# Row statistics of the second layer norm computed where the residual is made, and kept in SBUF

## What was changed

The statistics of `x1` are taken by DVE from `xres` in the attention phase (`residual_stats`), one sequence behind, between `transpose_blocks(7)` and `rope_part(1)`. For the last sequence they come at the end. POOL turns them into scale and shift (`residual_shift`) after `norm_rstd` and before `rope_sum(1)`, and writes them into `shift2`, an SBUF table of 16 x 3 values per row that both phases see. In the second phase DVE's `norm2_stats` is gone, and POOL's `norm2` only copies the two values of the sequence. The load of `xres` waits for the statistics too.

```diff
...
@@ -191,6 +198,7 @@
                         sp.wait_ge(qkT_ps, 3 * c + 3)
                     else:
                         sp.wait_ge(x1_out, 16 * b)
+                        sp.wait_ge(xst_step, 4 * b)
                     sp.wait_ge(const_in, 48)
                     sp.dma_start(xres[:], x[b]).then_inc(xres_in, 16)
                 if project:
@@ -491,6 +499,18 @@
                     hs = slice(g * GROUP, (g + 1) * GROUP)
                     nc.vector.reciprocal(rl[:, hs], lsum[:, hs]).then_inc(rl_done, 1)
 
+                def residual_stats(n):
+                    dve.wait_ge(x1_done, 2 * n + 2)
+                    for i in range(2):
+                        nc.vector.bn_stats(xst[:, i, :], xres[:, i * HALF:(i + 1) * HALF]).then_inc(xst_step, 1)
+                    dve.wait_ge(xst_step, 4 * n + 2)
+                    if not isinstance(n, int) or n > 0:
+                        dve.wait_ge(shift_step, 2 * n)
+                    nc.vector.memset(pause[:], 0.0)
+                    nc.vector.bn_aggr(xmv[:], xst[:, :, :]).then_inc(xst_step, 1)
+                    dve.wait_ge(xst_step, 4 * n + 3)
+                    nc.vector.tensor_scalar(xve[:], xmv[:, 1:2], LN_EPS, None, ALU.add).then_inc(xst_step, 1)
+
                 def transpose_blocks(g):
                     dve.wait_ge(p_done, 8 * b + g + 1)
                     flat = prob(g).rearrange("p j k -> p (j k)")
@@ -523,6 +543,8 @@
                         norm_stats()
                     transpose_blocks(6)
                     transpose_blocks(7)
+                    if not first:
+                        residual_stats(b - 1)
                     if project:
                         rope_part(1)
                     attend_out(0)
@@ -557,16 +579,28 @@
                 if project:
                     row_reciprocal(b + 1, 2)
 
+                if attend and not project:
+                    residual_stats(b)
+
             dve.wait_ge(const_in, 48)
             iterations(dve, body)
 
         @block.gpsimd
         def _(pool):
             nc.gpsimd.memset(mhalf[:], -0.5).then_inc(mhalf_set, 1)
-            pool.wait_ge(mhalf_set, 1)
+            nc.gpsimd.memset(minus[:], -1.0).then_inc(mhalf_set, 1)
+            pool.wait_ge(mhalf_set, 2)
 
             def body(b, attend, project, norm, first=False):
                 c = b + 1
+
+                def residual_shift(n):
+                    pool.wait_ge(xst_step, 4 * n + 4)
+                    nc.gpsimd.tensor_tensor(shift2[:, n, 1:2], xve[:], mhalf[:], ALU.pow).then_inc(xr_done, 1)
+                    pool.wait_ge(xr_done, n + 1)
+                    nc.gpsimd.tensor_tensor(shift2[:, n, 2:3], xmv[:, 0:1], shift2[:, n, 1:2], ALU.mult).then_inc(shift_step, 1)
+                    pool.wait_ge(shift_step, 2 * n + 1)
+                    nc.gpsimd.tensor_tensor(shift2[:, n, 0:1], shift2[:, n, 2:3], minus[:], ALU.mult).then_inc(shift_step, 1)
 
                 def norm_rstd():
                     pool.wait_ge(stat_step, 4 * (b + 2) + 4)
@@ -589,9 +623,13 @@
                             rope_sum(0)
                     if norm:
                         norm_rstd()
+                    if not first:
+                        residual_shift(b - 1)
                 if project:
                     for i in range(1 if attend else 0, 3):
                         rope_sum(i)
+                if attend and not project:
+                    residual_shift(b)
                 if norm and not attend:
                     norm_rstd()
 
@@ -691,7 +729,7 @@
     return chain.iteration((k - BASES[n] - 2) % 6 + 1)
 
 
-def autocorrelation_phase(nc, x1, ctx_in, ident, dft, w24, base, wb, facts, early, rows):
+def autocorrelation_phase(nc, x1, shift2, ctx_in, ident, dft, w24, base, wb, facts, early, rows):
 
 
 
...
@@ -997,10 +1031,11 @@
                 nc.scalar.activation(c_hi[par][:], cin[:], ACT.Copy).then_inc(chi_done, 1)
 
             def normalise(n):
-                act.wait_ge(nb2_step, 2 * (n + 1))
+                act.wait_ge(nb2_done, n + 1)
+                act.wait_ge(x_in, 16 * (n + 1))
                 if later(n, 0):
                     act.wait_ge(xnl_done, n)
-                nc.scalar.activation(xn[:], xin[:], ACT.Identity, bias=nb2[:, 1:2], scale=rstd2[:]).then_inc(xn_done, 1)
+                nc.scalar.activation(xn[:], xin[:], ACT.Identity, bias=nb2[:, 0:1], scale=nb2[:, 1:2]).then_inc(xn_done, 1)
                 act.wait_ge(xn_done, n + 1)
                 if later(n, 0):
                     act.wait_ge(q_ps, n)
@@ -1082,17 +1117,6 @@
             nc.vector.tensor_tensor(fwd_lo[:, :, :], mats[:, 0:4, :], fwd_hi[:, :, :].bitcast(F32),
                                     ALU.subtract).then_inc(fwd_lo_done, 1)
 
-            def norm2_stats(n):
-                dve.wait_ge(x_in, 16 * (n + 1))
-                for i in range(2):
-                    nc.vector.bn_stats(st2[:, i, :], xin[:, i * HALF:(i + 1) * HALF]).then_inc(n2_step, 1)
-                dve.wait_ge(n2_step, 4 * n + 2)
-                nc.vector.memset(pause[:, 2:3], 0.0)
-                nc.vector.bn_aggr(mv2[:], st2[:, :, :]).then_inc(n2_step, 1)
-                dve.wait_ge(n2_step, 4 * n + 3)
-                nc.vector.tensor_scalar(ve2[:], mv2[:, 1:2], LN_EPS, None, ALU.add).then_inc(n2_step, 1)
-
-            norm2_stats(0)
             issued = [0]
 
             def sink(to, most=1000):
@@ -1189,8 +1213,6 @@
                             up_to(b, 1)
                 if far:
                     products()
-                if ahead:
-                    norm2_stats(b + 2)
                 if near:
 
                     for i in range(KD):
@@ -1272,12 +1294,9 @@
 
             def norm2(n):
 
-                pool.wait_ge(n2_step, 4 * n + 4)
-                TT(rstd2[:], ve2[:], mhalf, ALU.pow).then_inc(rstd2_done, 1)
-                pool.wait_ge(rstd2_done, n + 1)
-                TT(nb2[:, 0:1], mv2[:, 0:1], rstd2[:], ALU.mult).then_inc(nb2_step, 1)
-                pool.wait_ge(nb2_step, 2 * n + 1)
-                TT(nb2[:, 1:2], nb2[:, 0:1], minus, ALU.mult).then_inc(nb2_step, 1)
+                if later(n, 0):
+                    pool.wait_ge(xn_done, n)
+                TT(nb2[:], shift2[:, n, 0:2], one.to_broadcast([P, 2]), ALU.mult).then_inc(nb2_done, 1)
 
             def split_normalised(n):
                 pool.wait_ge(xnh_done, n + 1)
...
```

More of the change, by code:

```diff
@@ L43, with attention_phase @@
 AX = mybir.AxisListType
-def attention_phase(nc, x, wq, wk, wv, wo, ident, causal, rope, x1):
+def attention_phase(nc, x, wq, wk, wv, wo, ident, causal, rope, x1, shift2):
     wo_v = wo.rearrange("(G s j d) n -> G s d j n", G=2, s=STRIPS, j=GROUP)
@@ L79, in attention_phase @@
         pause = sb("pause", [P, 1], F32)
+        xst = sb("xst", [P, 2, 6], F32)
+        xmv = sb("xmv", [P, 2], F32)
+        xve = sb("xve", [P, 1], F32)
+        minus = sb("minus", [P, 1], F32)
         negm = sb("negm", [P, NH], F32)
@@ L142, in attention_phase @@
         x1_done = sem("x1_done")
+        xst_step = sem("xst_step")
+        xr_done = sem("xr_done")
+        shift_step = sem("shift_step")
         block = ctx.enter_context(nc.Block())
@@ L743, in autocorrelation_phase @@
         xpT = sb("xpT", [P, 2, T])
[L744 to L747, removed]
         st3 = sb("st3", [P, 2, 6])
@@ L777, in autocorrelation_phase @@
         row_out = [sem(f"row_out{i}") for i in range(2)]
-        n2_step = sem("n2_step"); rstd2_done = sem("rstd2_done"); nb2_step = sem("nb2_step"); xn_done = sem("xn_done")
+        nb2_done = sem("nb2_done"); xn_done = sem("xn_done")
         xnh_done = sem("xnh_done"); xnl_done = sem("xnl_done")
@@ L1681, in build @@
     rows = nc.dram_tensor("rows", [B, T, ROW], F32).ap()
-    attention_phase(nc, x, wq, wk, wv, wo, ident, causal, rope, x1)
     with ExitStack() as kept:
+        shift2 = kept.enter_context(nc.sbuf_tensor("shift2", [P, B, 3], F32))
+        attention_phase(nc, x, wq, wk, wv, wo, ident, causal, rope, x1, shift2)
         facts = kept.enter_context(nc.sbuf_tensor("facts", [P, B, FACTS], F32))
@@ L1686, in build @@
         early = Chain(nc, kept, "early", facts[:, 0:EARLY, 0:NS * NS], early_h)
-        autocorrelation_phase(nc, x1, ctx, ident, dft, w24, base, wb, facts, early, rows)
+        autocorrelation_phase(nc, x1, shift2, ctx, ident, dft, w24, base, wb, facts, early, rows)
         mixing_phase(nc, rows, facts, early, gate, ident, out)
```

## What the kernel has to compute

```python
x = x + attention(layernorm(x), Wq, Wk, Wv, Wo)          # x: (16, 128, 1024), here "x1" is this sum
x = x + autocorrelation(layernorm(x), ctx, ctx)          # this layernorm is "the second normalisation"
x = x + ffn(layernorm(x), W_res, W_pre, W_post, ...)     # 4-stream mixing, Sinkhorn with 50 iterations

def layernorm(x, eps=1e-5):
    m, v = mean(x, -1), var(x, -1)
    return (x - m) / sqrt(v + eps)
```

## The kernel as it stood

| | before |
|---|---|
| median of 3 runs | 1370.2 us (1369.1 to 1370.73) |
| the profiled execution, its own time | 1372.38 us |
| span of the profiled execution | 1370.5 us, mean granted clock 0.917 |

### Its profile

The page is one execution under the profiler, slowest core; times in us unless marked ns, Lnnn a source line. Parts: engine busy times, 40 slices in busy tenths (PEclk is TensorE's granted clock), DMA queues, the critical chain, the costliest instruction groups (busy, mean ns, idle before and its releaser), DMA issues. The chain is left out here.

```text
span 1370.5 us, 24326 instructions
## 1 busy us (share of the span) xinstructions
PE 1130.3 (82%) x8176; PEld 847.3 (62%) x8176; DVE 1057.1 (77%) x3103; ACT 571.6 (42%) x1630; POOL 440.4 (32%) x556
## 2 busy tenths in 40 slices
PE   5779999999999999985599899998888886087183
PEld 4557777777777787764466666665565553066172
DVE  5676777777666676653488878888998976999998
ACT  3534444444444444442455555565444531311100
POOL 0313333333333333331333333333233210063094
PEclk9889999999999999996799999999889987588696
DMA  9311011111111111101311122111111210622012
GB/s 288 77 37 39 32 50 52 52 52 52 52 52 52 52 52 52 38 31 66 114 47 66 66 85 110 66 66 66 66 66 66 75 60 19 251 69 80 20 62 92
DMA packets 30958, 95.52 MB, mean 70 GB/s; under 512 B 4016, under 2 KB 10160, under 8 KB 30896
## 3 DMA queue, kind: packets, MB, share of 16 engines
q1 hardware_dynamic: 30896, 94.76, 20.0%
HBM read 64.34 MB, written 27.26 MB: 67 GB/s over the span
## 5 line engine op out<-in xcount | busy, mean ns | idle before, releaser
L585 POOL TENSOR_TENSOR prob_G<-prob_G,rl 128x512 f32<-128x512 f32 x96 | 99.9, 1041 | 289.8 <-DVE rl L492 289.8
L239 PE MATMUL ps_qkv<-w_hi,xT_hi 128*128 128x512 f32 x384 | 156.6, 408 | 21.3 <-DVE prob_G L497 9.2
L375 ACT ACTIVATE prob_G<-prob_G,negm 128x128 f32<-128x128 f32 x384 | 148.9, 389 | 59.3 <-DVE negm L435 59.3
L240 PE MATMUL ps_qkv<-w_lo,xT_hi 128*128 128x512 f32 x384 | 150.9, 393 | 0.0
L241 PE MATMUL ps_qkv<-w_hi,xT_lo 128*128 128x512 f32 x384 | 150.9, 393 | 0.0
L460 DVE TENSOR_TENSOR xT_lo<-ps_t,xT_hi 128x512 fp32r<-128x512 f32 x32 | 22.1, 692 | 125.8 <-ACT xT_hi L415 125.8
L901 PE MATMUL pair<-c_tw,c_mats 128*128 128x512 f32 x256 | 116.4, 598 | 1.6 <-DVE c_tw L1136 1.6
L313 PE MATMUL ps_qkv<-wo_hi,aT_hi 128*128 128x512 f32 x256 | 110.0, 430 | 0.0
L314 PE MATMUL ps_qkv<-wo_lo,aT_hi 128*128 128x512 f32 x256 | 102.6, 401 | 0.0
L315 PE MATMUL ps_qkv<-wo_hi,aT_lo 128*128 128x512 f32 x256 | 102.5, 400 | 0.0
L239 PEld LDWEIGHTS ps_qkv<-w_hi,xT_hi 128*128 128x128 f32 x384 | 72.9, 190 | 47.2 <-issue 24.5
(11 more groups left out here) (201 smaller groups left out, 2928.7 us busy)
## 6 DMA issues: line engine op xcount, KB each, us to landing
rows<-c_row SPq DMA_DIRECT2D x16, 640.0 KB, 3.6
xin<-in_x SPq DMA_DIRECT2D x16, 512.0 KB, 3.4
xres<-in_x SPq DMA_DIRECT2D x16, 512.0 KB, 5.0
x<-xres SPq DMA_DIRECT2D x16, 512.0 KB, 2.7
c_xin<-x SPq DMA_DIRECT2D x16, 512.0 KB, 5.5
c_cin<-in_ctx SPq DMA_DIRECT2D x16, 512.0 KB, 4.4
c_b_xres<-x SPq DMA_DIRECT2D x16, 512.0 KB, 5.9
m_late_row<-rows SPq DMA_DIRECT2D x10, 640.0 KB, 11.7
```

The lines of the kernel that those rows point to most:

```text
L239: nc.tensor.matmul(ps_qkv[:, n, :], xT_hi[:, k, :], w_hi[:, k, cols], start=k == 0, stop=False)
L240: nc.tensor.matmul(ps_qkv[:, n, :], xT_hi[:, k, :], w_lo[:, k, cols], start=False, stop=False)
L375: r = nc.scalar.activation(prob(g)[:, j, :], prob(g)[:, j, :], ACT.Exp, bias=negm[:, h:h + 1], accum_out=lsum[:, h:h + 1])
L585: nc.gpsimd.tensor_tensor(prob(g), prob(g), rl[:, g * GROUP:(g + 1) * GROUP].rearrange("p (j o) -> p j o", o=1).to_broadcast([P, GROUP, T] ...
```

## Expected

PE was taken to bound the attention phase, busy 49.4 of 50 us. The terms summed to 1370.2 + 18.5 - 10.5 = 1378.2 us; the prediction was 1378 us, with a range of 1372 to 1383.

## On the chip

New time over old: 1.0058, so slower.

| | before | after |
|---|---|---|
| median | 1370.5 us (1369.1 to 1370.9, 4 runs) | 1378.4 us (1377.6 to 1378.8, 4 runs) |
| ratio to before | | 1.0058, 95% interval 1.0045 to 1.0071 |
| the profiled execution, its own time | 1372.4 us | 1377.6 us |
| its span | 1370.5 us | 1375.8 us |

The profiled execution of the kernel before is a fifth one and lies 1.9 us above the median of the four.

The account below looks back on a forecast made before the run.

Parts of the forecast that it names:

- PE's stall in the attention phase: PE, waiting for `aT_lo` before its last projection part, stands about 1.3 us in 13 iterations; 1.6 us more in the last.
- The attention term: Attention phase: 13 x 1.3 = 17 us of PE waiting plus 1.6 in the last iteration, about +18.5 us.
- The gain of the second phase: Second phase: DVE loses 1.6 us of work per sequence, which saves about 10.5 us in all.
- The seven iterations without Sinkhorn steps: Second phase: DVE would wait for PE's logits instead, so they give only 7 x 0.3 = 2 us.
- The five iterations with Sinkhorn steps: Second phase: PE waits about 3 us for DVE each time, so the whole 1.6 us comes back, 8 us.
- An earlier start of the first normalisation: Second phase: the first normalisation starts 0.6 us earlier, counted in the gain of about 10.5 us.
- one way to the other side: Attention phase: PE's existing wait absorbs the stall, only the second phase's gain stays, 1360 us; faster by over 0.2% had 0.08.

Follow-up runs that it names:

- the attention part alone: Against the kernel before: statistics and table made in the attention phase, but the second phase still takes its own statistics and ignores the table; 1395.2 us, ratio 1.0172.

## Looking back

### Why the prediction was right in its sum, with two terms too small

The forecast was 1378 us and slower; measured were 1378.4 us. The direction and the cause were right. Two terms were too small, the cost by 4.4 us and the gain by 7.2 us, and the two misses cancel in part. By the two traces the change costs 5.2 us and not the 8 us forecast. The medians differ by 7.9 us, since the profiled execution of the kernel before was 1.9 us slower than its median and that of the changed kernel 0.7 us faster. That the sum, 1378.2 us, came out to within 0.2 us was therefore in part luck.

**The main cause is PE's stall in the attention phase.** The change puts DVE work ahead of `aT_lo`, for which PE waits before its last projection part. DVE had 0.43 us in hand. The forecast was a stall of 1.3 us in each of 13 iterations and 1.6 us in the last. The trace after shows stalls of 1.26 to 1.31 us in twelve of them and 1.42 us in the thirteenth, and an extra wait of 1.6 us in the last iteration (3.47 for 1.85). With the attention part alone the kernel took 1395.2 us, 24 more than the kernel before. With the whole change but `aT_lo` made ahead of the statistics it took 1355.1 us, 23 less than the changed kernel, while the same move in the kernel before changed nothing (1371.1 us both). So nearly all of the loss comes from the place of the work. The work itself is not quite free: in the better place the last store of the attention phase is still issued 6.4 us later than in a kernel with the same tiles and no statistics there.

**The attention term was mis-sized: 18.5 us forecast, 22.9 measured.** From store to store of `x1` an iteration takes 36.49 us before and 37.89 after, 1.40 more and not 1.3. Two of the 13 iterations take 39.4 to 39.5 us, 1.5 more each, at a granted clock of 0.96 instead of 1.00, a term that the forecast did not have. So 13 x 1.4 + 2 x 1.5 + 1.8 = 23 us.

The 1.40 is itself the difference of two sizes that the forecast missed. These lines, of the kernel before and then of the changed one, hold the stretch from PE's earlier wait in an iteration to its first matmul after the last projection part:

```profile
332.79 0.49 PE L239 MATMUL ps_qkv<-w_hi,xT_hi 128*128 128x512 f32 x1 [0.64 <-DVE prob_G L497]
...
340.86 0.30 PE L266 MATMUL ps_s<-prob_G,v_rel 32*32 32x128 f32 x2
```

```profile
304.63 0.49 PE L247 MATMUL ps_qkv<-w_hi,xT_hi 128*128 128x512 f32 x1 [0.63 <-DVE prob_G L517]
...
314.28 0.30 PE L274 MATMUL ps_s<-prob_G,v_rel 32*32 32x128 f32 x2
```

It takes 8.07 us before and 9.65 after, 1.58 more. The moved operations take 1.8 us of DVE here, where 1.6 had been read from three like them, so that `aT_lo` is 1.8 us later. PE starts 1.46 us later than it would have, of which 1.29 count as idle, and its first matmul after the stall holds up the next by another 0.1 us (0.33 between their starts for 0.23). The rest of the iteration is 0.18 us shorter than before (28.23 for 28.41). It is as short in the kernel that takes no statistics at all, so that is no effect of the stall.

**The gain of the second phase was mis-sized: 10.5 us forecast, 17.7 measured.** It has two parts:

- The seven iterations without Sinkhorn steps were forecast to give 0.3 us each, since DVE would next wait for PE's logits. That wait came (0.96 us), and yet six of them give 0.7 to 0.75 each at the same clock (28.15 to 27.42, 28.27 to 27.55). The step that failed is that only the start of the gate steps (those that DVE takes from the logits to `xp`) was looked at. They start about 0.4 us sooner after the logits (0.04 us for 0.39 to 0.48), and are 0.3 to 0.4 us shorter by themselves (in one iteration 8.30 us for 8.68 up to PE's `xp` transposes). Before, POOL's `xn_lo` lay over them, and a tiny DVE operation ended only with it, after 0.47 to 0.56 us instead of 0.17. With the earlier start of the normalisation POOL is done before it. The seventh had a clock of 0.94 before (29.64 us), which makes their sum 6.2 us (199.6 to 193.4). The kernel before with only the `aT_lo` call moved has no such iteration and takes 198.4, so 5 us of the 6.2 are the steady part.
- The five iterations with Sinkhorn steps were forecast to give back the 1.6 us of DVE work in full, 8 us. They give 11.7 us (162.4 to 150.8). PE's idle time over the five fell by 7.7 us (22.4 to 14.7), near the 8 forecast. The term that was missing is PE's busy time, 3.9 us less (140.0 to 136.1) with the same matmuls. Where PE's stall for `xp` fell from 3.0 to 1.35 us, the clock stayed up more (1.00 for 0.94, 0.94 for 0.90). It isn't so in each iteration: where the stall fell from 4.9 to 2.8 us, the clock went from 0.93 to 0.90, and the gain was only 0.9 us. That the shorter stalls keep the clock up is read from these rows and was not run by itself. The 11.7 us as such repeats: three kernels with the statistics in the second phase take 162.4 to 163.1 us for the five, and three without them 150.8 each.

An earlier start of the first normalisation, forecast at 0.6 us, isn't seen: from the last store to the first `xp` transposes it is 85.2 us before and 85.6 after.

The forecast named one way to the other side: PE's stall would replace the wait that PE already has in the same iteration. It didn't happen. That wait is for the transposes of the first half, ahead of the new one, and is as long in all six traces (0.63 to 0.64 us, and 0.45 in the thirteenth iteration).

### What to carry to other kernels

Work that is moved to an engine with idle time costs little only if it stands behind whatever the limiting engine waits for next. An engine that is 65% busy can have no slack at one point of its order: here 0.43 us, for 1.8 us of work. Moving one call turned a loss of 0.6% into a gain of 1.2%, so look for the consumer that waits, and put its tile first. A stall on PE can cost more than its length: here 1.58 us for 1.29 us of idle time, and 1.5 us more where the clock fell. A stall that is shortened can give back more than its length in the same way.

### What the runs showed of the hardware

A stall of 1.3 us was at times followed by PE's lower clock level. This is the timeline of PE in the changed kernel in one of the two longer iterations:

```profile
236.07 0.50 PE L247 MATMUL ps_qkv<-w_hi,xT_hi 128*128 128x512 f32 x1 [1.29 <-DVE aT_lo L463]
236.40 0.39 PE L248 MATMUL ps_qkv<-w_lo,xT_hi 128*128 128x512 f32 x1
...
238.74 0.79 PE L321 MATMUL ps_qkv<-wo_hi,aT_hi 128*128 128x512 f32 x1
239.34 0.63 PE L322 MATMUL ps_qkv<-wo_lo,aT_hi 128*128 128x512 f32 x1
...
241.74 0.39 PE L322 MATMUL ps_qkv<-wo_lo,aT_hi 128*128 128x512 f32 x1
```

The matmuls of the same shape take 0.39 us, then 0.63, then 0.39 again, with starts 0.23 and 0.43 us apart. From 238.2 to 241.5 us the granted clock is 0.50, the lower of the two levels (1.2 and 2.4 GHz), and 1.00 before and after. Of 26 iterations with this stall in two traces 5 had a granted clock of 0.96. Of 52 in the four traces without it (the wait of 0.45 to 0.64 us is in all of them) none had. In which iterations it falls differs between the two traces (the 4th and 9th of one, the 2nd, 7th and 12th of the other). In the second phase, a stall of 3 us ahead of the `xp` transposes had them at 0.69 us, one of 1.35 us at 0.44. But another of 3 us, in the kernel before, had them at 0.44 too:

```profile
992.94 0.69 PE L920 MATMUL pair<-c_b_idf,c_xp 128*128 128x128 f32 x2 [3.01 <-DVE c_xp L1176]
```

```profile
1006.67 0.44 PE L954 MATMUL pair<-c_b_idf,c_xp 128*128 128x128 f32 x2 [1.35 <-DVE c_xp L1200]
```

```profile
1056.34 0.44 PE L920 MATMUL pair<-c_b_idf,c_xp 128*128 128x128 f32 x2 [2.97 <-DVE c_xp L1176]
```

The other surprise is how POOL holds DVE. In the kernel before, a DVE operation on 128 x 8 values takes 0.56 us, and ends at 836.46 us, when POOL's ends (834.08 + 2.36 = 836.44):

```profile
834.08 2.36 POOL L1286 TENSOR_TENSOR c_xn_lo<-c_xn,c_xn_hi 128x1024 fp32r<-128x1024 f32 x1 [2.52 <-ACT c_xn_hi L1007]
...
835.90 0.56 DVE L1151 TENSOR_TENSOR c_hd<-c_lg,c_hx 128x8 f32<-128x8 f32 x1
```

In the changed kernel POOL's operation ends at 855.23 and the DVE one, which starts at 855.48, takes 0.17 us. Over all 16 sequences it takes 157 to 560 ns before and 157 to 169 ns after. The eight that take 474 ns or more before all end within 0.03 us of POOL's operation. The Trainium skill, "SBUF — State Buffer", section "SBUF: two separate sides", says that VectorE and GpSimd share a pair of ports as an exclusive lock: a VectorE operation with two SBUF inputs contends for it with a GpSimd operation that reads SBUF, and the one that starts first holds it for its whole instruction. The trace agrees: here the end of the one is the end of the other to 0.02 us.
